# Mixture-of-experts kernel: second layer with both weight parts as 512 moving columns

### What does this kernel compute?

```python
D, E, F, TOP_K = 256, 8, 1024, 2
logits = flat @ gate_w + gate_b
topv, topi = lax.top_k(logits, TOP_K)
topw = softmax(topv)
routing = zeros_like(logits).at[arange(T)[:, None], topi].set(topw)

def body(acc, params):
    W1e, b1e, W2e, b2e, we = params
    h = jax.nn.gelu(flat @ W1e + b1e, approximate=False)
    out = h @ W2e + b2e
    return (acc + out * we[:, None], None)
```

### What was edited?

The upper and the lower part of the second layer's weights now lie side by side in one tile, for each 128 inner values 256 columns of either. For one load of h_hi a single matmul moves all 512 columns: pY's first half gets h_hi x upper, its second half h_hi x lower. The matmul of h_lo x upper stays, with 256 columns, into the first half. VectorE adds the first half and the bias in a new instruction, and the second half in the one that also sums the row. The split of the weights writes to the new places; the first layer's tiles are renamed.

```diff
--- before.py
+++ after.py
@@ -132,8 +132,10 @@
         sb("pad_to_64", [P, 8], F32)
         w_stage = [sb(f"w_stage{i}", [P, 2, FC * D], F32) for i in range(2)]
 
-        w_hi = [sb("w_hi0", [P, 2, FC * D], F32R), None]
-        w_lo = [sb("w_lo0", [P, 2, FC * D], F32R), None]
+        w1_hi = [sb("w1_hi0", [P, FC * D], F32R), None]
+        w1_lo = [sb("w1_lo0", [P, FC * D], F32R), None]
+
+        w2_both = [sb("w2_both0", [P, FC, 2, D], F32R), None]
         weights_in = [sem(f"weights_in{i}") for i in range(2)]
         w_hi_ready = [sem("w1_hi_ready"), sem("w2_hi_ready")]
         w_split = [sem("w1_split"), sem("w2_split")]
@@ -161,17 +163,32 @@
 
 
 
+        def staged(par, i, q):
+
+            piece = w_stage[par][:, i, q * WQ:(q + 1) * WQ]
+            return piece.rearrange("p (c d) -> p c d", d=D) if i else piece
+
+        def high_part(par, i, q):
+
+            if i:
+                return w2_both[par][:, q * FC // SPLITS:(q + 1) * FC // SPLITS, 0, :]
+            return w1_hi[par][:, q * WQ:(q + 1) * WQ]
+
+        def low_part(par, i, q):
+
+            if i:
+                return w2_both[par][:, q * FC // SPLITS:(q + 1) * FC // SPLITS, 1, :]
+            return w1_lo[par][:, q * WQ:(q + 1) * WQ]
+
         def high_piece(act, e, par, i, q):
 
-            act.activation(w_hi[par][:, i, q * WQ:(q + 1) * WQ], w_stage[par][:, i, q * WQ:(q + 1) * WQ],
-                           ACT.Copy).then_inc(w_hi_ready[i], 1)
+            act.activation(high_part(par, i, q), staged(par, i, q), ACT.Copy).then_inc(w_hi_ready[i], 1)
 
         def low_piece(dve, e, par, i, q):
 
-            piece = slice(q * WQ, (q + 1) * WQ)
             dve.wait_ge(w_hi_ready[i], e * SPLITS + q + 1)
-            low = dve.tensor_tensor(w_lo[par][:, i, piece], w_stage[par][:, i, piece],
-                                    w_hi[par][:, i, piece].bitcast(F32), ALU.subtract)
+            low = dve.tensor_tensor(low_part(par, i, q), staged(par, i, q), high_part(par, i, q).bitcast(F32),
+                                    ALU.subtract)
             if q == SPLITS - 1:
                 low.then_inc(w_split[i], 1)
 
@@ -931,8 +948,9 @@
                 return sem(name, ectx)
 
             se("pad_to_128", [P, 24], F32)
-            w_hi[1] = se("w_hi1", [P, 2, FC * D], F32R)
-            w_lo[1] = se("w_lo1", [P, 2, FC * D], F32R)
+            w1_hi[1] = se("w1_hi1", [P, FC * D], F32R)
+            w1_lo[1] = se("w1_lo1", [P, FC * D], F32R)
+            w2_both[1] = se("w2_both1", [P, FC, 2, D], F32R)
             xeT_hi = se("xeT_hi", [P, KC, TM], F32R)
             xeT_lo = se("xeT_lo", [P, KC, TM], F32R)
             h = se("h", [P, FC, TM], F32)
@@ -960,6 +978,7 @@
             h_split = sm("h_split")
             l2_done = sm("l2_done")
             tag_link = sm("tag_link")
+            y_biased = sm("y_biased")
             y_added = sm("y_added")
             y_ready = sm("y_ready")
             y_meant = sm("y_meant")
@@ -1134,7 +1153,7 @@
                         hold(pe, w_split[0], e + 1, passed)
 
                     def tile(e, par, g):
-                        hi, lo = w_hi[par], w_lo[par]
+                        hi, lo, both = w1_hi[par], w1_lo[par], w2_both[par]
                         pe.wait_ge(xeT_ready, g + 1)
                         for bk in range(4):
                             for i in range(2):
@@ -1142,7 +1161,7 @@
                                 for k in range(KC):
                                     col = slice(k * F + c * P, k * F + (c + 1) * P)
                                     for w, x in ((lo, xeT_hi), (hi, xeT_hi), (hi, xeT_lo)):
-                                        mm = pe.matmul(pL[:, bk, i * TM:(i + 1) * TM], w[:, 0, col], x[:, k, :],
+                                        mm = pe.matmul(pL[:, bk, i * TM:(i + 1) * TM], w[:, col], x[:, k, :],
                                                        start=(k == 0 and w is lo), stop=(k == KC - 1 and x is xeT_lo))
                             mm.then_inc(l1_done, 1)
                         turn(g + 1)
@@ -1153,9 +1172,10 @@
                                 pe.wait_ge(h_split, 4 * g + c // 2 + 1 + ONE)
                             for i in range(TM // P):
                                 rows = slice(i * P, (i + 1) * P)
-                                for s, w in ((h_lo, hi), (h_hi, hi), (h_hi, lo)):
-                                    mm = pe.matmul(pY[:, i, 0:D], s[:, c, rows], w[:, 1, c * D:(c + 1) * D],
-                                                   start=(c == 0 and s is h_lo), stop=(c == FC - 1 and w is lo))
+                                pe.matmul(pY[:, i, :], h_hi[:, c, rows], both[:, c, :, :].rearrange("p s d -> p (s d)"),
+                                          start=(c == 0), stop=False)
+                                mm = pe.matmul(pY[:, i, 0:D], h_lo[:, c, rows], both[:, c, 0, :],
+                                               start=False, stop=(c == FC - 1))
                                 if c == FC - 1:
                                     mm.then_inc(l2_done, 1)
 
@@ -1199,8 +1219,11 @@
 
                     def take_rows(e, g, i):
                         dve.wait_ge(l2_done, 2 * g + i + 1 + ONE)
-                        dve.scalar_tensor_tensor(out=y[:, i, :], in0=pY[:, i, 0:D], scalar=1.0,
-                                                 in1=b2_all[:, bass.ds(e, 1), :].rearrange("p e d -> p (e d)"),
+                        dve.tensor_tensor(y[:, i, :], pY[:, i, 0:D],
+                                          b2_all[:, bass.ds(e, 1), :].rearrange("p e d -> p (e d)"),
+                                          ALU.add).then_inc(y_biased, 1)
+                        dve.wait_ge(y_biased, 2 * g + i + 1)
+                        dve.scalar_tensor_tensor(out=y[:, i, :], in0=pY[:, i, D:2 * D], scalar=1.0, in1=y[:, i, :],
                                                  op0=ALU.mult, op1=ALU.add,
                                                  accum_out=y_mean[:, i:i + 1]).then_inc(y_added, 1)
                         dve.wait_ge(y_added, 2 * g + i + 1 + ONE)
```

### What did one profiled run look like?

One profiled execution on the slowest core, in us unless ns is written; L12 is line 12 of the kernel. 1 busy time (PEld: TensorE's weight loads), 2 busy tenths in 40 slices (PEclk: granted clock), 3 DMA queues, 4 the chain that ended last, 5 costly groups with the idle time before them and its releaser, 6 DMA issues. The chain is left out here.

```text
span 718.7 us, 14362 instructions
## 1 busy us (share of the span) xinstructions
PE 559.7 (78%) x4170; PEld 503.6 (70%) x4175; DVE 485.2 (68%) x1571; ACT 296.9 (41%) x673; POOL 182.1 (25%) x153
## 2 busy tenths in 40 slices
PE   2768748648523099899999999999899999999700
PEld 2536335335201099899999999999899999999700
DVE  5988828637554067796766767677967676797547
ACT  4565624715422054562333324256424233654250
POOL 2000250350342422232322313223213223222300
PEclk9969857858756589999999999999999999999955
DMA  9960020120121553662223323235623232523286
GB/s 292 312 246 0 31 89 0 37 82 0 45 74 63 161 178 45 165 160 45 44 45 44 52 50 44 44 44 163 159 44 44 44 44 50 155 47 44 50 269 212
DMA packets 52876, 66.79 MB, mean 93 GB/s; under 512 B 4870, under 2 KB 47340, under 8 KB 52716
## 3 DMA queue, kind: packets, MB, share of 16 engines
q1 hardware_dynamic: 37740, 46.81, 20.5%
q0 software_dynamic: 14016, 18.56, 15.2%
q10 hardware_dynamic: 1088, 1.07, 0.5%
HBM read 38.26 MB, written 28.74 MB: 93 GB/s over the span
## 5 line engine op out<-in xcount | busy, mean ns | idle before, releaser
L1079 ACT ACTIVATE h<-pL,b_now 128x256 f32<-128x256 f32 x288 | 120.8, 472 | 238.9 <-PE pL L1145 232.4
L1058 POOL DMA_INDIRECT sum_y<-y,dest x72 | 115.7, 1607 | 312.6 <-DVE y L1210 301.6
L1145 PE MATMUL pL<-xeT_hi,w_lo 128*128 128x256 f32 x576 | 161.9, 281 | 7.2 <-issue 5.5
L1157 PE MATMUL pY<-w_hi,h_lo 128*128 128x256 f32 x576 | 163.3, 283 | 1.1 <-DVE h_lo L1183 1.1
L1145 PE MATMUL pL<-xeT_lo,w_hi 128*128 128x256 f32 x576 | 160.7, 279 | 0.0
L1145 PE MATMUL pL<-xeT_hi,w_hi 128*128 128x256 f32 x576 | 160.7, 279 | 0.0
L1157 PE MATMUL pY<-w_hi,h_hi 128*128 128x256 f32 x576 | 160.2, 278 | 0.0
L1157 PE MATMUL pY<-w_lo,h_hi 128*128 128x256 f32 x576 | 160.1, 278 | 0.0
L1145 PEld LDWEIGHTS pL<-xeT_hi,w_lo 128*128 128x128 f32 x576 | 109.0, 189 | 9.2 <-issue 6.9
L158 POOL DMA_INDIRECT sorted_x<-xrow,slot_i x64 | 62.1, 970 | 187.8 <-DVE xrow L783 162.6
L1157 PEld LDWEIGHTS pY<-w_hi,h_lo 128*128 128x128 f32 x576 | 108.5, 188 | 1.5 <-DVE h_lo L1183 1.5
(11 more groups left out here) (185 smaller groups left out, 699.7 us busy)
## 6 DMA issues: line engine op xcount, KB each, us to landing
w_stage<-w SPq DMA_DIRECT2D x16, 1024.0 KB, 8.5
xt<-sorted_x SPq DMA_DIRECT2D x38, 260.0 KB
sum_y<-fill SPq DMA_DIRECT2D x1, 4352.0 KB, 25.1
w_stage<-sum_y SPq DMA_DIRECT2D x8, 512.0 KB, 5.1
out<-z SPq DMA_DIRECT2D x8, 512.0 KB, 3.0
x_all<-x SPq DMA_DIRECT2D x3, 1024.0 KB, 8.8
sum_y<-y,dest POOLq DMA_INDIRECT x72, 3.9
sorted_x<-fill ACTq DMA_DIRECT2D x4, 260.0 KB
```

The costliest lines, as they stand in the source:

```text
L1058: pool.indirect_dma_start(out=sum_y, out_offset=bass.IndirectOffsetOnAxis(ap=dest[:, i:i + 1], axis=0), in_=y[:, i, :], in_offset=None, co ...
L1079: a = act.activation(h[:, c, :], pL[:, bk, i * TM:(i + 1) * TM], ACT.Gelu, bias=b1_now[par][:, c:c + 1])
L1145: mm = pe.matmul(pL[:, bk, i * TM:(i + 1) * TM], w[:, 0, col], x[:, k, :], start=(k == 0 and w is lo), stop=(k == KC - 1 and x is xeT_lo))
L1157: mm = pe.matmul(pY[:, i, 0:D], s[:, c, rows], w[:, 1, c * D:(c + 1) * D], start=(c == 0 and s is h_lo), stop=(c == FC - 1 and w is lo))
```

### How fast was the old version?

| what | value |
|---|---|
| time, median of 3 runs | 720.02 us (718.8 to 720.2) |
| profiled execution, its own time | 720.48 us |
| its span | 718.7 us |
| mean granted TensorE clock | 0.887 of full speed |
| TensorE matmul busy | 559.7 us (78%), 4170 instructions |
| TensorE weight load busy | 503.6 us (70%), 4175 instructions |
| VectorE busy | 485.2 us (68%), 1571 instructions |
| ScalarE busy | 296.9 us (41%) |
| GpSimd busy | 182.1 us (25%) |

### What happened to the run time?

The edit cost 2.0% of the run time.

The changed kernel takes 734.4 us (median of 8 runs, 733.1 to 735.0) against 720.1 us for the kernel before (8 runs, 717.0 to 722.1). The ratio is 1.0199 (95% interval 1.0181 to 1.0217): 14.3 us slower. Slower was forecast, but by 4.5 us, and the time is outside the range.

A forecast was written before the change was run, and what follows sets the result against it. The prediction took TensorE's matmul spacing to set the time from 252 to 679 us. It summed 720.0 + 3.3 + 1.5 + 0.4 = 725.2 and took 724.5 us, as attention's spacing may hold contention; range 717.5 to 729.

The forecast's parts named there:

- Slower was forecast: Whole kernel: slower by over 0.2%, chance 0.65; within 0.2%, chance 0.17.
- dropping loads gives TensorE nothing: Second layer: the dropped loads were hidden already; a 512-column matmul takes 232.3 ns, two of 256 columns 226.6 ns.
- The way it named to a faster kernel: TensorE's stream: 6.6 ns fixed cost per matmul, 576 fewer give back 3.8 us, time 716.6 us; faster, chance 0.18.
- the term for the wide matmul: Second layer on TensorE: 576 pairs replaced, each costing 5.7 ns more, 3.3 us in all.
- Its smaller reading: TensorE from 252 to 679 us: matmuls almost without a gap, waits of only about 7 us in all.
- VectorE's added pass, 1.5 us in the tiles and 0.4 us at the end: 72 more passes of 420 ns, 30 us, mostly hidden; 1.5 us lost in experts' first tiles, 0.4 us at the end.
- The chain: First tiles of experts: later y delays its scatter and TensorE's wait for xeT_lo, 0.4 to 0.8 us in some of seven.
- The end was as forecast: After the last tile: its y leaves about 0.4 us later.

The follow-up runs named there:

- run 36: No label: 36 counts matmuls. That run is the changed kernel with one 512-column matmul per tile, the others two of 256: 731.6 us, ratio 1.0193.

### Why the prediction had the direction but not the size

**What happened.** The change costs 14.3 us (720.1 to 734.4 us, ratio 1.0199), by two causes that add up. The larger is the width of the new matmuls, which acts mainly through TensorE's spacing. In the kernel before, matmuls of 256 columns start 113.3 ns apart (the short spacing) in 20 first and 25 second layers of 36, 117.8 ns apart (the long one) in 12 and 7, and 120.0 ns apart in four of each, all at the full clock. With 512-column matmuls in the second layer no layer of either kind is at the short spacing. With each 512-column matmul replaced by two of 256 and everything else kept, the ratio fell from 1.0199 to 1.0087: the width is worth 1.0199 / 1.0087 = 1.011, 8 us, and with the two intervals taken together about 6 to 10 us. The smaller is VectorE's added pass: put into the kernel before by itself it took the ratio to 1.0069, 5 us. The new places of the weights by themselves gave 1.0012, interval 0.9991 to 1.0033, nothing. That the two add up is seen in the kernel with all 512-column matmuls and VectorE's single pass: its ratio was 1.0120, and 1.0120 x 1.0069 = 1.0190, 13.7 of the 14.3 us.

**Right: dropping loads gives TensorE nothing.** The prediction held that a wide matmul saves a load and still costs no less than two narrow ones, from attention's 512-column matmuls, 232.3 ns apart, against twice 113.3 ns. After the change a wide one takes 235 ns and its narrow partner 118 ns, 353 ns a pair against 340 ns for three narrow ones at the short spacing. Even against three at the long spacing (3 x 117.8 = 353 ns) nothing is won. The way it named to a faster kernel, a fixed cost of 6.6 ns per matmul that 576 fewer would give back for a time of 716.6 us, is refuted: what exceeds the columns at 2.4 GHz grew with the columns, from 106.7 to 113.3 or 117.8 ns at 256 and from 213.3 to 235 ns at 512.

The Trainium skill, in "TensorE: Matmul & The Clock Gate", section "Back-to-back issue gap", puts the gap of an isolated matmul of N columns at the full clock at N / 2.4 + 2.5 ns, and says of a stream of loads and matmuls that both set its spacing. By the formula a pair would be an estimated 325 ns and a triple an estimated 327.5 ns, 1.4 us less over 576 of each; this case's traces have 353 ns for the pair and 340 ns for the triple at the short spacing, float32r with a load for each matmul, and the measurement decides.

**Wrong: the term for the wide matmul, 3.3 us where the width cost 8 us.** The prediction charged each of 576 wide matmuls 5.7 ns more than the two narrow ones that it replaces, took all other matmuls to stay at 113.3 ns, and lowered its sum a little because attention's spacing might hold some contention. The wide matmul took 235 ns, more than in attention and 8 ns more than two narrow ones at the short spacing, and it costs its neighbours more than itself. The 48 first-layer matmuls of a tile went from 113.3 to 117.8 ns although nothing in them was changed, 5.54 - 5.33 = 0.21 us a tile, and the second layer lost 5.60 - 5.43 = 0.17 us. With narrow matmuls and all else as changed, 22 first and 27 second layers of 36 were at the short spacing: 22 x 0.21 + 27 x 0.17 = 9.2 us to lose. In the profiled executions of these two kernels the expert stage took 428.7 us with narrow matmuls and 441.3 us with wide ones, and 11.7 of these 12.6 us lie inside the layers: roughly the 9.2 us, and 2.6 us in one first layer at a lowered clock. With VectorE's single pass the stage took 424.2 us with narrow and 434.6 us with wide matmuls, and there too all of the difference lies inside the layers. That it is a state of the stream and not the sum of single costs is shown by the runs with fewer wide matmuls: with them in only half of the second layer the ratio was 1.0233, with a single one at the end of each tile 1.0193 (interval 1.0156 to 1.0230), as much as with all sixteen. In that last run 36 narrow matmuls behind the wide one took 4.24 us, and 18 of the next tile's second layer, which no wide one had yet preceded in that tile, 2.12 us.

That there is more than one spacing could be read before the change. The prediction took one undisturbed tile for all. Its smaller reading, that TensorE waits about 7 us in the stage, holds for 270 to 680 us; from 252 to 679 us TensorE was idle for 7.8 us, and the sum does not depend on it.

**Wrong in size: VectorE's added pass, 1.5 us in the tiles and 0.4 us at the end, where it cost 5 us.** The prediction took the added pass to be as long as the one it joins, 420 ns, and it was, 419 ns. The Trainium skill, "VectorE: DVE Perf Modes", section "The TRN2 errata — SBUF-src ops pay a fixed extra latency per instruction", gives (N + 151) / 0.96 ns for a float32 tensor_tensor of N elements, by which 256 would take an estimated 424 ns; this trace has 419 ns for one that reads PSUM. That most of the 30 us of passes would vanish in VectorE's waits was right too. The chain was the wrong one. The prediction let the delay go through the scatter of y and xeT_lo, the lower part of the next tile's rows. But TensorE's wait for xeT_lo, 1.7 us before, was 0.3 us with the pass alone, and its wait for h_lo, the lower part of the inner values, rose from 1.1 to 3.8 us (4.9 us with the full change). By the starts, the time between turning the next rows and the second layer rose from 2.6 us in all to 7.4 us with the pass alone, which is the 5 us. In the first tile of an expert VectorE also splits weights and runs almost without idle time, so two passes of 0.42 us push back what it does next, which is the split of the next tile's inner values. One of these waits, behind an expert with a single tile, lasted 1.68 us. The end was as forecast: from the last matmul of the stage to the end of the span it was 40.3 us before and 40.6 us after.

**What stays open.** Why the stream has several spacings, and why one 512-column matmul takes the short one away, no run shows. One more loss is seen but not explained. At one entry to an expert TensorE waited 3.72 us for nothing that the profile shows, and then ran below the full clock. The second fence shows four stretches of 5 us, where the third number from the right is the mean granted clock: 0.72 and 0.60 in the two that begin at 305 and 310 us.

```profile
308.28 0.57 PE L1164 MATMUL pL<-xeT_hi,w_lo 128*128 128x256 f32 x1 [3.72 <-issue]
```

```profile
300.00:305.00 5.00, 4.56 (x26) 3.68 (x25) 4.77 (x14) 3.69 (x8) 0.00 (x0) 1.00 0.25 50
305.00:310.00 5.00, 1.72 (x8) 1.73 (x9) 4.46 (x14) 0.00 (x0) 2.30 (x2) 0.72 0.36 71
310.00:315.00 5.00, 5.00 (x29) 5.00 (x29) 2.75 (x5) 2.04 (x5) 1.10 (x1) 0.60 0.78 261
315.00:320.00 5.00, 5.00 (x36) 4.64 (x36) 4.64 (x12) 4.72 (x11) 0.00 (x0) 1.00 0.66 200
```

That first layer spanned 8.2 us, against 5.6 us in the kernel before. In the profiles of the four kernels with any 512-column matmul this wait was 2.2 to 3.7 us and this first layer 7.2 to 8.3 us; in the four without they were 0.7 to 1.7 us and 5.6 us. That is one execution of each; it accounts for up to 4.6 us of the changed kernel's profiled execution, which with 736.7 us was longer than the 733.1 to 735.0 us of the timed ones. In the profiled executions the spacing is the larger part. How much of the wait is in the timed runs, and so how the 8 us of the width divide between the two, was not measured.

### What carries over to other kernels?

Before pricing a change to a dense stream of matmuls, measure its start-to-start spacing in every tile, not in one: if it has more than one level, the change may decide which one all the other matmuls get, and that can outweigh its own instructions. Fewer and wider float32r matmuls saved nothing here, where 576 loads went with them: ask first whether the loads show in the spacing at all. A pass added to a helper engine that is idle a third of the time is priced in the stretches where that engine is full, and by what it does next there.

### What did the runs show of the hardware that was not expected?

- At the full granted clock, float32r matmuls of 256 columns with a load each ran at one of three steady spacings, 113.3, 117.8 or 120.0 ns. In the kernel before the spacing changed across the turning of the next tile's rows in 7 of 36 tiles. From a second layer straight into the next first one it stayed in 24 of 27 cases, and the three changes were into or out of tiles at 120.0 ns. The eight first layers behind a wait of TensorE were all at one of the two longer spacings.
- The 120.0 ns belonged to the four tiles whose weights lie in the second set of buffers, in the first layers of all eight kernels. Whether the place of the weights or something else of these tiles causes it, no run shows.
- One matmul of 512 columns per tile was enough to keep the first layers off the short spacing: 0 of 36 first layers at 113.3 ns, against 22 of 36 with none.
- A 512-column float32r matmul took 235 ns beside a 256-column one of 118 ns, both about 0.46 ns a column, where a column at 2.4 GHz is 0.417 ns.
